# Two attention and expert layers on one core: tables as rows by TensorE, another opening order, and second experts' rows added in DRAM

### Which function is being tuned?

```python
# x (16, 112, 256), ctx (16, 375, 256); every _layernorm is over 256, without scale
x = x + xcond(_layernorm(x), ctx, ctx, tau, delta, *L0)   # 16 heads of 16, softmax over 375 keys
x = x + ffn0(_layernorm(x), ...)   # 64 experts of inner size 128, 8 chosen per row, + a shared expert of 256
x = x + xcond(_layernorm(x), ctx, ctx, tau, delta, *L1)
x = x + ffn1(_layernorm(x), ...)   # 8 experts of inner size 704, 2 chosen per row
return x

# ffn0: y = sum over the 8 chosen e of coef[t,e] * (silu(x Wg[e]) * (x Wu[e])) Wd[e]  +  (silu(x SWg) * (x SWu)) SWd
# ffn1: y = sum over the 2 chosen e of cw[t,e]  * (silu(x W1[e]) * (x W3[e])) W2[e]
```

### What does the change do?

Tables: VectorE leaves them as columns of floats; TensorE multiplies each column by the identity, which gives rows in PSUM, and ScalarE (rows 0 and 1) and VectorE (rows 2 to 4) copy them into the table in SBUF. No table goes through DRAM.

Stages: of the shared expert of layer 0, two quarters stay between attention and the expert loop and two come behind the loop, on TensorE ahead of layer 1's opening. The opening of layer 1 does its first block through scores and maxima before it combines the second. Unused tiles of y_d are zeroed in attention 0 by ScalarE's queue, no longer in the branches of unused turns, which lose their bodies. The output row numbers of blocks 4 to 15 are computed in that opening.

Second experts: each scattered row of layer 1 carries two more columns, its weight and its row number. ScalarE evicts a tile with its weights as scale, and GpSimd adds the tile to a DRAM copy of the residual (acc) by an indirect DMA with an add, one at a time. Two copies from acc to out end the kernel. GpSimd now loads the tiles of this loop, and SyncE the weights. Layer 1's scatters are moved within the block, as its gathers are.

```diff
-                      (("K0", 1), ("V2", 0), ("V01", 0), ("K1", 1), ("XT", 0), ("Q", 0), ("XT", 1), ("Q", 1)))
+                      (("XT", 0), ("Q", 0), ("V2", 0), ("V01", 0), ("K0", 1), ("K1", 1), ("BO", 0), ("ROWS", 0), ("MAX", 0), ("XT", 1), ("Q", 1)))
...
@@ sync
-                sp.dma_start(tab_d[l].rearrange("k (c p) -> p k c", p=P), tabc[:, :, :], allow_slow_non_contiguous=True).then_inc(s_tabo, 16)
-                sp.wait_ge(s_tabo, 16 * (l + 1))
-                sp.dma_start(tabr[:, :, :], tab_d[l].rearrange("(o k) t -> o k t", o=1)).then_inc(s_tabi, 16)
...
-                    with sp.Else():
-
-                        sp.dma_start(y_d[l][bass.ds(first * P - P if l else first * P, L.unroll * P), :].rearrange("(t p) d -> p t d", p=P),
-                                     zrow[:, :].unsqueeze(1).to_broadcast([P, L.unroll, D])).then_inc(s_yfill, 16)
...
+                for first, count in ((0, B - 1), (B - 1, 1)):
+                    sp.wait_ge(ev["OP"], B + first + count)
+                    sp.dma_start(acc[first * Q:(first + count) * Q, :].rearrange("(b q) d -> q b d", q=Q), resid[:, first:first + count, :]).then_inc(s_acc, 16)
...
+            sp.wait_ge(s_fin, 1)
+            sp.dma_start(result[0:P // 2], added[0:P // 2]).then_inc(s_out, 16)
+            sp.wait_ge(s_out, 32)
@@ tensor
+                def table_rows():
+
+                    pe.wait_ge(s_route, TABLES_READY[l])
+                    if l == 0:
+                        pe.wait_ge(s_sev, SEV_CREDIT + 2)
+                    else:
+                        pe.wait_ge(ev["RK"], 2 * B)
+                    for r in range(5):
+                        for j in range(2):
+                            dst, col, width = (M0, (r * 2 + j) * P, P) if r < 2 else (M1, j * P, P) if r == 2 else (M1, 2 * P + (r - 3) * P + j * (P // 2), P // 2)
+                            last = pe.matmul(dst[0:1, col:col + width], tabc[:, r, j:j + 1], ident[:, 0:width], start=True, stop=True)
+                        if r in (1, 4):
+                            last.then_inc(s_tabm, 1)
...
             def shared():
-                pe.wait_ge(ev["RK"], B)
-                with pe.Fori(0, 3) as i:
+
+                pe.wait_ge(s_tiles, 1)
+                for i in range(2, 4):
+                    shared_up(i)
                     shared_down(i)
-                    shared_up(i + 1)
-                shared_down(3)
...
             attention(L0)
+            experts0()
             shared()
-            experts0()
             attention(L1)
@@ vector
+                def first1():
+                    opening(SP_OPEN)
+                    shared_products(2)
+                    for b in range(3):
+                        for part in range(4):
+                            if (b, part) == (0, 2):
+                                shared_rows(2)
+                            extra(f"C{part}", base + b, b, b % 2)
+                            if b < 2:
+                                output_rows(4 * b + part + 4)
+                        extra("MOM", base + b, b, b % 2)
+                        if b == 0:
+                            shared_products(3)
+                        extra("LN1", base + b, b, b % 2)
+                        if b == 0:
+                            shared_rows(3)
+                            close()
+                            start(SP_OPEN + 1)
+                            bias()
+                            for i in range(2):
+                                for p in range(2):
+                                    row_max(base, i, p)
...
             def xT_ev(l, t, u, src):
                 dve.wait_ge(s_txt[l], t + 1)
+                if l:
+                    wait(dve, s_add, t * 16 - 48)
+                    hold(dve)
+                    dve.tensor_copy(gate_w[:, u:u + 1], xb[1][:, u, D:D + 1])
+                    dve.tensor_copy(ids[:, u:u + 1], xb[1][:, u, D + 1:WIDE])
...
-            for b in range(B):
-                dve.wait_ge(s_gat1[b % FINAL], 16 * L1.K * (b // FINAL + 1))
-                link(after().scalar_tensor_tensor(resid[:, b, :], yg1[:, b % FINAL, 0, :], w8[1][:, b, 0:1], resid[:, b, :], ALU.mult, ALU.add))
...
-                link_signal(after().scalar_tensor_tensor(fin[:, b % 2, :], yg1[:, b % FINAL, 1, :], w8[1][:, b, 1:2], resid[:, b, :], ALU.mult, ALU.add), s_cmb, B + 1 + b)
@@ scalar
+                        act.dma_start(y_d[bass.ds((b * some + SURE) * P, some * P), :].rearrange("(t p) d -> p t d", p=P),
+                                      zrow[:, 0:D].unsqueeze(1).to_broadcast([P, some, D])).then_inc(s_zero, 16)
...
+                def y_ev(t, u):
+
+                    act.wait_ge(s_dn[1], t + 2)
+                    wait(act, s_add, t * 16 - 48)
+                    act.activation(yb[:, u, :], bank[7][:, 0:D], ACT.Identity, scale=gate_w[:, u:u + 1]).then_inc(s_ye[1], 1)
...
+            act.wait_ge(s_fin, 1)
+            act.dma_start(result[P // 2:], added[P // 2:]).then_inc(s_out, 16)
@@ gpsimd
+                def add_tile(t, u):
+
+                    pool.wait_ge(s_ye[1], t + 1)
+                    wait(pool, s_add, t * 16)
+                    hold(pool)
+                    pool.indirect_dma_start(acc, bass.IndirectOffsetOnAxis(ap=ids[:, u:u + 1], axis=0), yb[:, u, :], None, compute_op=ALU.add).then_inc(s_add, 16)
...
-            for b in range(B):
-                if b >= FINAL:
-                    pool.wait_ge(s_cmb, B + 1 + b - FINAL)
-                for k in range(L1.K):
-                    pool.indirect_dma_start(yg1[:, b % FINAL, k, :], None, y_d[1], bass.IndirectOffsetOnAxis(ap=yidx_all[:, b, k:k + 1], axis=0)).then_inc(s_gat1[b % FINAL], 16)
```

More of the change, by code:

```diff
@@ L296, in build @@
         s_sgu, s_ssil, s_sh, s_sdn, s_sev = (sem(x) for x in ("sh_up_mm", "sh_silu", "sh_h", "sh_down_mm", "sh_ev"))
-        s_out = [sem(f"out_done{u}") for u in range(2)]
+        s_out = sem("out_done")
         s_held = [sem(f"held_{e}") for e in ("sync", "vector", "gpsimd")]
@@ L434, in stream, with rows_in @@
                     body(base + b, b, b % 2)
-            def tile_loads(L):
-                l = L.number
+            def rows_in(l):
                 for u in range(2):
                     sp.wait_ge(s_scat[u], scat_count(l, B // 2))
-                sp.wait_ge(s_route, TABLES_READY[l])
-                sp.dma_start(tab_d[l].rearrange("k (c p) -> p k c", p=P), tabc[:, :, :], allow_slow_non_contiguous=True).then_inc(s_tabo, 16)
-                sp.wait_ge(s_tabo, 16 * (l + 1))
-                sp.dma_start(tabr[:, :, :], tab_d[l].rearrange("(o k) t -> o k t", o=1)).then_inc(s_tabi, 16)
[L445 to L460, removed]
@@ new lines, in rows_in, with load_tile, tiles0, loads @@
+                sp.wait_ge(s_zero, 16 * (2 * B + 1 if l == 0 else 2 * B + L1.E + 2))
+            def load_tile(l, u, row):
+                sp.dma_start(xb[l][:, u, :], xs_d[l][bass.ds(row, P), :]).then_inc(s_xfirst[u] if l else s_xl[0][u], 16)
+            def tiles0():
+                L = L0
+                sp.wait_ge(s_tabi, 2)
+                def loads(first):
+                    rows = table_values(SP, 0, first, EDGE, L.E * L.region)
+                    needs = table_values(SP, 2, first, EDGE, L.E)
+                    for u in range(EDGE):
+                        sp.wait_ge(s_txt[0], first + (u - EDGE + 1))
+                        sp.wait_ge(s_wr[0], needs[u])
+                        load_tile(0, u, rows[u])
+                rows = table_values(SP, 0, 0, EDGE, L.E * L.region)
+                rows_in(0)
+                for u in range(EDGE):
+                    load_tile(0, u, rows[u])
+                loads(EDGE)
@@ L488, in _ @@
             key_rows(B, 0)
-            tile_loads(L0)
-            sp.wait_ge(s_dn[0], L0.tiles + 1)
+            tiles0()
             stream(L1)
[L492 to L501, removed]
+            tiles1()
+            sp.wait_ge(s_fin, 1)
+            sp.dma_start(result[0:P // 2], added[0:P // 2]).then_inc(s_out, 16)
+            sp.wait_ge(s_out, 32)
         @block.tensor
@@ L644, in body @@
+                    if l == 0:
+                        pe.wait_ge(s_wts[l], REST_IN[l])
+                        for sm, v in free[1]:
+                            wait(pe, sm, v)
+                        bias_rows()
+                        score_rows(n, 0, 0)
+                        score_rows(n, 0, 1)
+                        max_T(n, 0, free[0])
                 def body(n, b, u):
                     free = [[(s_mev, n * NQ + 1)], [(ev["LG"], n - 1)]]
+                    if l and not in_layer(b, -1):
+                        free[0].append((ev["Q"], n + 2))
@@ L824, in experts1 @@
                     first = i * L.unroll + EDGE
-                    with pe.If(first < end):
+                    with pe.If(first - 1 < end):
                         col = columns(first - 1, L.unroll)
@@ L828, in experts1 @@
                             body(first + u, u % 4, col[u])
```

(124 more changed lines are left out.)

426 lines of the change are left out of this document (237 added, 189 removed).

### What does the profiler show before the change?

One profiled execution on the slowest core, in us unless ns is written; L12 is line 12 of the kernel. 1 busy time (PEld: TensorE's weight loads), 2 busy tenths in 40 slices (PEclk: granted clock), 3 DMA queues, 4 the chain that ended last, 5 costly groups with the idle time before them and its releaser, 6 DMA issues. The chain is left out here.

```text
span 1477.1 us, 40521 instructions
## 1 busy us (share of the span) xinstructions
PE 1242.9 (84%) x12614; PEld 955.0 (65%) x12615; DVE 879.1 (60%) x2766; ACT 500.2 (34%) x1240; POOL 434.9 (29%) x589
## 2 busy tenths in 40 slices
PE   5899999999877999996279998989996299999950
PEld 3566666665545999994146666656664299999950
DVE  2368788886676666662347767676764463444423
ACT  1355555453311444442035444444542011121110
POOL 0024554454341001000745555555221000000025
PEclk8799999998598999998569999998985699999985
DMA  7123434443224678857323433332213104223224
GB/s 190 53 75 110 113 110 111 110 108 88 83 60 147 191 220 263 239 167 241 95 74 87 100 80 94 78 93 75 72 38 128 28 23 157 99 89 118 77 64 120
DMA packets 118140, 164.96 MB, mean 112 GB/s; under 512 B 29426, under 2 KB 99026, under 8 KB 116932
## 3 DMA queue, kind: packets, MB, share of 16 engines
q0 software_dynamic: 19072, 67.13, 15.9%
q1 hardware_dynamic: 62036, 56.03, 14.0%
q10 hardware_dynamic: 36960, 40.93, 8.6%
HBM read 89.63 MB, written 58.21 MB: 100 GB/s over the span
## 5 line engine op out<-in xcount | busy, mean ns | idle before, releaser
L925 DVE TENSOR_REDUCE mx<-banks 112x2 f32<-112x750 f32 x256 | 235.1, 934 | 83.4 <-PE banks L584 81.2
L1616 POOL DMA_INDIRECT xs_d<-xns,idx x160 | 156.3, 977 | 193.6 <-PE banks L606 154.6
L1365 ACT ACTIVATE shared_buf<-banks 125x672 f32<-125x672 f32 x256 | 173.0, 728 | 75.5 <-PE banks L606 75.5
L799 PEld LDWEIGHTS banks<-xT,attn_buf 128*128 128x128 f32 x1408 | 163.8, 194 | 6.4 <-DVE xT L1221 4.5
L799 PE MATMUL banks<-xT,attn_buf 128*128 128x128 f32 x1408 | 164.7, 277 | 3.5 <-DVE xT L1221 3.5
L743 PE MATMUL banks<-xT,staged 128*128 128x128 f32 x1064 | 143.9, 279 | 6.6 <-DVE staged L1230 6.6
L1626 POOL DMA_INDIRECT kept<-y_d,yidx x128 | 125.7, 982 | 75.7 <-PE banks L606 35.2
L606 PE MATMUL banks<-attn_buf 18*125 18x112 f32 x3072 | 130.5, 303 | 14.9 <-DVE mx L925 14.0
L584 PE MATMUL banks<-attn_buf 17*112 17x375 f32 x1024 | 125.0, 560 | 13.5 <-DVE mx L925 12.7
L743 PEld LDWEIGHTS banks<-xT,staged 128*128 128x128 f32 x1064 | 131.3, 194 | 7.9 <-DVE xT L1221 7.2
L606 PEld LDWEIGHTS banks<-attn_buf 18*125 18x125 f32 x3072 | 106.3, 201 | 44.8 <-DVE mx L925 25.0
(11 more groups left out here) (191 smaller groups left out, 1789.1 us busy)
## 6 DMA issues: line engine op xcount, KB each, us to landing
shared_buf<-xs_d SPq DMA_DIRECT2D x172, 128.0 KB, 2.3
y_d<-shared_buf ACTq DMA_DIRECT2D x164, 128.0 KB, 2.5
ringbuf<-in_we POOLq DMA_DIRECT2D x8, 2176.0 KB, 9.6
ringbuf<-in_we POOLq DMA_DIRECT2D x32, 384.0 KB, 4.6
attn_buf<-attn_buf SPq DMA_DIRECT2D x128, 93.8 KB
attn_buf<-in_ctxT ACTq DMA_DIRECT2D x26, 375.0 KB
xs_d<-zrow ACTq DMA_DIRECT2D x16, 512.0 KB, 3.2
y_d<-zrow SPq DMA_DIRECT2D x6, 1024.0 KB, 9.2
```

What stands on the lines that cost most here:

```text
L799: last = pe.matmul(dst, staged[:, u % 2, k * 2 * L.I + c * P:k * 2 * L.I + (c + 1) * P], xT[:, u % 2, k, :], start=(k == 0), stop=(k == KD ...
L925: dve.tensor_reduce(mx[:, i % 2, 2 * p:2 * p + 2], banks[0:Q, 2 * p:2 * p + 2, 0:S], AX.X, ALU.max).then_inc(s_max, 1)
L1365: act.activation(pT[:, slot:slot + 2, :], banks[0:KT, first_bank:first_bank + 2, 0:ST * Q], ACT.Exp, scale=0.25).then_inc(s_exp, 1)
L1616: pool.indirect_dma_start(xs_d[L.number], bass.IndirectOffsetOnAxis(ap=idx[:, b % 2, k:k + 1], axis=0), xns[:, b % 4, :], None).then_inc(s ...
```

### How long did it take before?

| what | us |
|---|---|
| median of 3 runs (lowest to highest) | 1473.24 (1467.95 to 1477.11) |
| the profiled execution: its time, its span | 1479.25, 1477.1 |
| TensorE busy in the span | 1242.9 (84%) |
| granted clock of TensorE, whole span | 0.889 |
| attention 1, 748 to 1136: granted clock | 0.88 |
| attention 0, 74 to 333: granted clock | 1.00 |
| one tile of the second expert loop (between two evictions, 1413.92 and 1421.64) | 7.72 |
| tables to DRAM, from issue to landing | 10.3 |
| a scatter of 112 rows to xs_d, from issue to landing | 2.7 |
| last 37 us of the span: TensorE busy, DVE busy, POOL busy | 0.00, 11.61, 19.75 |

### What did the forecast say?

TensorE was taken as nearly full in attention and expert loops, with losses at four seams where it waits. Their gains, 20 + 10 + 8 + 36 = 74 us, took 1473 to about 1399 us, range 1370 to 1425.

### Did it help?

The kernel now needs 5.8% less time.

The changed kernel took 1388.45 us in the median of 4 runs (1385.63 to 1391.84). The kernel before took 1474.78 us in 4 runs beside it (1467.95 to 1477.11). The ratio is 0.942, with a 95% interval of 0.9398 to 0.9442. The profiled spans are 1386.7 and 1477.1 us, 90.4 us apart, with a mean granted clock of 0.918 after and 0.889 before; the medians are 86.3 us apart, as the execution that was profiled before was one of the longer ones (1479.25 us).

The account below looks back on a forecast made before the run.

Parts of the forecast that it names:

- four seams: First tables, opening of layer 1, second tables and end, where TensorE waits: 20 + 10 + 8 + 36 = 74 us off.
- The end: After layer 1's last tile: adding tiles in DRAM leaves one add and a copy, some 17 us; 36 us off.
- The way to lose: Chained adds in layer 1's expert loop: at 11.5 us against 7.72 per tile, 117 us more, about 1516; thought unlikely.
- First tables: Between layer 0's attention and experts: tables readable near 432, weights asked for 11 us sooner, half the shared expert deferred; 20 off.
- Opening of layer 1: Between the layers: earlier gathers and first-block scores not waiting, against some 20 us of shared products; about 10 us off.
- Second tables and the tiles behind them: Before and in layer 1's expert loop: 6 us off without the DRAM trip, 2 more without row numbers between first tiles.
- Attention 1: Layer 1's attention, granted clock 0.88 against 1.00 in attention 0: may shift either way with the moved gathers; no size.

### Why was the prediction right about the direction and the size, and where its steps missed?

The forecast was 1399 us, 1370 to 1425; 1388.45 was measured. The forecast summed four seams at which TensorE stood idle, to 74 us; the profiles show 80.9 us at these seams, 10.8 us in attention 1 and the first expert loop, for which nothing had been summed, and 1.3 us lost up to the end of attention 0: 90.4 in all. That the total came near is in part luck: the end and the two table stages gave 14.2 us more than forecast, the opening 7.4 less.

**The end is the main cause, and it was undersized: 36 us forecast, 41.6 measured.** Before, 55.46 us passed between the last tile's eviction and the end of the span, in a chain of 32 gathers, weighted adds and stores, with TensorE busy for 2.85 of them. After, one add (3.9 us in the median) and two copies of 896 KB, side by side on two queues in 5.6 and 7.8 us, take 13.83. The forecast had 17 us for them. With the old end put back alone, and all other stages as changed, this stretch was 52.50 us again and the kernel took 1430.51 us, where the changed kernel would take an estimated 1393.0 on that chip (0.942 times the 1478.79 us of the kernel before): 37.5 us, the largest single share of the gain.

**The way to lose did not come about.** The forecast feared that the adds, each of which waits for the one before it, might take 11.5 us each where a tile of the loop takes 7.72. They took 3.9 us in the median of 31 (3.7 to 8.4), and 24 times GpSimd waited for the next tile's eviction and not for an add. Six times it did wait for an add, and that was absorbed: all 31 evictions came 7.72 to 7.81 us apart, each waiting for TensorE. The loop took 248.62 us with the adds and 249.40 with the old end back: the adds are hidden. The argument from the plain scatter's 2.7 us held for the median, and says nothing of the longest. The Trainium skill, page "DMA: Bandwidth & Descriptors", section "Rules for kernel authors", says that an accumulating DMA reads its destination and writes it later, so that another write of the same bytes in between is lost, and that one should wait for the earlier DMA's semaphore. The kernel adds one tile at a time, in accord with that; no run here has two adds in flight together.

**First tables: 20 us forecast, 24.6 measured; the cause is mostly the deferred shared expert, not the table.** The change computes these tables on TensorE rather than sending them through DRAM, and puts two of the shared expert's four quarters off until after the expert loop. With all four quarters in front again the stretch from the last ranking product to the first expert product was 50.29 us instead of 29.76; with the tables through DRAM again it was 36.84. So the deferral brings 20.5 us, and the table 7.1 on top of it; with all quarters in front the table brings only 4.1 (54.39 to 50.29), because TensorE was busy with the shared expert while the table was under way. The forecast had both mechanisms, and was 4.6 us short.

**Opening of layer 1: 10 us forecast, 2.6 measured. This step failed.** It said that scores and maxima of the first block no longer wait for the other two blocks, and counted that as a gain. It had 30 us of gains, about 14 from earlier gathers and so some 16 from this order, against 20 for the deferred shared products. The gathers did start 15.6 us sooner behind the loop. With the old order put back, and the early gathers and deferred products kept, the opening took 68.89 us instead of 75.03, and the kernel 1379.17 us, a ratio of 0.9332 (0.929 to 0.9375) against 0.942 (0.9398 to 0.9442). So the new order costs 6.1 us in the opening: the first half of the first block's scores comes earlier, but VectorE waits 10.45 us for the bias product instead of combining the second block, whose rows TensorE then lacks for 13.34 us. The deferred shared products cost 7.3 us here (67.76 without them), and not 20, which hid a part of the mistake. The balance, -15.6 + 6.1 + 7.3 = -2.2, is close to the -2.6 measured. One term stood at nothing in the forecast: the output row numbers of 12 blocks, which the change moves into the opening, are 10.3 us of work on VectorE there, eight blocks' worth of it ahead of rows that TensorE waits for; what they cost was not tried.

A row was misread as well. The product at 747.09 was taken for the first of the attention loop, and is the second quarter of the first block inside the opening. The loop's own first is the third quarter, at 750.72, which is 71.3 us behind the expert loop, and 61.4 after the change. By that event the opening won 9.9 us, near the 10 forecast, but this is no support for the step: with the old order put back it came at 62.5, so 8.8 of the 9.9 us need no new order, and 7.3 are lost again before the fourth quarter, which comes 13.6 us later instead of 6.4.

**Second tables and the tiles behind them: 8 us forecast, 12.0 measured.** The stretch up to the first expert product fell from 27.38 to 18.53 us (6 forecast, 8.9 measured), the loop from 251.75 to 248.62 (2 forecast for row numbers no longer computed between its first tiles, 3.1 measured). With the table through DRAM again the stretch was 25.82, so the table is worth 7.3 of its 8.9 us. TensorE turns a 5 KB table into rows in 3.58 us there, at a granted clock of 0.50 (1.92 us at the first tables, at 0.83), and the last copy out of PSUM ends 4.4 us after the first product. The DMA that wrote the table element by element took 10.3 us to land before, while one of 128 KB took 2.5. The Trainium skill, page "DMA: Bandwidth & Descriptors", section "Rules for kernel authors", says that a strided last dimension makes one descriptor per element and should be rearranged to be contiguous; the trace agrees: that DMA went in packets of 4 bytes, and took 10.3 us against 2.5.

**Attention 1: left open either way, and 7.4 us shorter.** 6.5 of them are TensorE's own busy time, at the same 4399 products (348.95 to 342.41 us), with a granted clock of 0.90 instead of 0.88. Putting the old end back brought 385.54 us back, with the moved gathers still in place; the kernels with the new end took 375.5 to 378.0. So in these profiles the gain comes with the new end, and not, as the forecast had thought possible, with the moved gathers. 5.2 us of it lie between two ranking products late in attention 1, where the granted clock is 0.56 or 0.57 with the old end and 0.89 or 0.90 without. What the old end does on VectorE inside attention 1 (some 29 instructions and 7 us more) may be behind that; it was not tried by itself, and the cause stays open. The 3.4 us of the first expert loop stay unexplained: it took 210.6 to 212.8 us in every kernel with the change or a part of it undone, against 214.5 before.

### What carries over to other kernels?

Work that comes after the last matmul was worth nearly its full length here (41.6 us less of it, in a kernel 86.3 us faster): add each result to its place while the next tile is computed, if one add (here 3.9 us in the median) is shorter than one tile (7.72 us), rather than gather and combine at the end. Work put off from one seam to another is not free where it lands: price it there too (here 20.5 us won, 7.3 paid). And before a chain is moved forward, look at who stands still for it: the engine that runs ahead with the first block may be the one on which all other blocks wait.

### What did the runs show of the hardware?

An indirect DMA that adds 128 rows of 1 KB in DRAM lands 3.9 us after its issue in the median of 31 (3.7 to 8.4), against 2.7 us for plain gathers and scatters of 112 rows in the kernel before; its instruction takes GpSimd 1.59 us in the median, against 0.93 for a plain gather at the end of the kernel before. Adding in DRAM thus takes 1.2 us more than a plain transfer of nearly the same size, little enough for the chain to fit behind a tile of 7.72 us.

A table of 5 KB is far quicker through TensorE and two copies (2.7 us at the first seam, 4.4 at the second) than through DRAM, where the writing DMA alone took 10.3 us.
